# Second pass, first part: linear layer of three own graphs, its input kept in DRAM

## The edit

Graph 0 is handled as before. For the own graphs at places 8, 16 and 24 the first pass only stores y to DRAM (`y_own`, 1,032 columns a partition). After the last graph's input has been used, SyncE loads all three y into the room of `hid`, and the second pass turns them (`p.oturn`), copies them (`p.otake`), multiplies them by W0 (`p.olin`), copies the product, adds the bias on GpSimd (`p.obias`) and stores `pre_bn` (`p.ostore`), in its first part, between the steps of graph 0. Some of the filler matmuls go, in that part. The load of graph 1's input (`a.load:1`) waits for its store and comes later in SyncE's order, between the low parts of q and `a.putshift:0`, and `p.x1:1` on VectorE comes some steps later. In the diff, which is cut, `p.v0:0` and the like are steps of graph 0.

```diff
@@ ORDER["tensor"]
...
-p.flip:0 w.first:8 p.q0:0 p.q1:0 p.k0:0 p.k1:0 p.v0:0 p.v1:0 w.first:4 a.half00:0 w.first:2 a.half01:0 w.first:2
-a.half10:0 w.first:2 a.half11:0 w.first:2 a.half20:0 w.first:2 a.half21:0 w.first:2 a.half30:0 w.first:2 a.half31:0
-w.first:2 a.half40:0 w.first:2 a.half41:0 w.first:2 a.half50:0 w.first:2 a.half51:0 w.first:2 a.half60:0 w.first:2
-a.half61:0 w.first:2 a.half70:0 w.first:2 a.half71:0 w.first:3 a.shift:0 w.first:10 a.scores00:0 a.scores01:0
-w.first:1 a.scores10:0 w.first:3 a.scores20:0 a.scores11:0 w.first:2 a.values00:0 a.scores21:0 a.values01:0
...
+p.flip:0 p.oturn0:1 p.oturn1:1 w.first:3 p.q0:0 p.q1:0 p.k0:0 p.k1:0 p.v0:0 p.v1:0 p.olin00:1 p.olin01:1 a.half00:0
+p.olin10:1 a.half01:0 p.olin11:1 a.half10:0 p.olin20:1 w.first:1 a.half11:0 p.olin21:1 w.first:1 a.half20:0 p.olin30:1
+w.first:1 a.half21:0 p.olin31:1 w.first:1 a.half30:0 p.oturn0:2 w.first:1 a.half31:0 p.oturn1:2 w.first:1 a.half40:0
+p.olin00:2 w.first:1 a.half41:0 p.olin01:2 w.first:1 a.half50:0 p.olin10:2 w.first:1 a.half51:0 p.olin11:2 w.first:1
+a.half60:0 p.olin20:2 w.first:1 a.half61:0 p.olin21:2 w.first:1 a.half70:0 p.olin30:2 w.first:1 a.half71:0 p.olin31:2
+w.first:1 a.shift:0 p.oturn0:3 p.oturn1:3 p.olin00:3 p.olin01:3 p.olin10:3 p.olin11:3 p.olin20:3 p.olin21:3 p.olin30:3
+p.olin31:3 w.first:2 a.scores00:0 a.scores01:0 w.first:1 a.scores10:0 w.first:3 a.scores20:0 a.scores11:0 w.first:2
+a.values00:0 a.scores21:0 a.values01:0 a.scores30:0 w.first:1 a.scores31:0 w.first:4 a.scores41:0 a.scores40:0
+w.first:3 a.values10:0 a.values11:0 a.scores50:0 w.first:5 a.scores60:0 a.scores51:0 w.first:4 a.values20:0
...
@@ ORDER["scalar"]
...
-p.rows:0 p.norm:0 p.flipc:0 p.qhigh:0 p.khigh:0 p.vc:0 a.shiftc:0 a.exp00:0 a.exp10:0 a.exp01:0 a.exp11:0 a.exp20:0
...
+p.rows:0 p.norm:0 p.flipc:0 p.otake0:1 p.otake1:1 p.qhigh:0 p.khigh:0 p.vc:0 p.otake2:1 p.otake3:1 p.otake0:2
+p.otake1:2 p.otake2:2 p.otake3:2 p.otake0:3 p.otake1:3 a.shiftc:0 p.otake2:3 p.otake3:3 a.exp00:0 a.exp10:0 a.exp01:0
...
@@ ORDER["gpsimd"]
...
-p.rstd:0 a.bias:0 a.mask0:0 a.mask1:0 p.rstd:1 a.mask2:0 a.mask3:0 a.mask4:0 a.mask5:0 a.mask6:0 a.mask7:0 b.rstd:0
...
+p.rstd:0 a.bias:0 p.obias:1 p.obias:2 p.obias:3 a.mask0:0 a.mask1:0 p.rstd:1 a.mask2:0 a.mask3:0 a.mask4:0 a.mask5:0
...
@@ ORDER["sync"]
...
-a.load0:0 a.load:0 a.load1:0 p.sortkh:0 a.load:1 b.load:0 p.sortkl:0 p.sortqh:0 a.load0:1 p.sortql:0 a.putshift:0
-p.sortkh:1 p.sortkl:1 p.sortqh:1 a.load1:1 p.sortql:1 a.load0:2 a.load:2 b.load:1 a.putshift:1 a.load1:2 p.sortkh:2
...
+a.load0:0 a.load:0 a.load1:0 p.sortkh:0 b.load:0 p.sortkl:0 p.sortqh:0 a.load0:1 p.sortql:0 p.ostore:1 a.load:1
+a.putshift:0 p.ostore:2 p.ostore:3 p.sortkh:1 p.sortkl:1 p.sortqh:1 a.load1:1 p.sortql:1 a.load0:2 a.load:2 b.load:1
...
+        y_own = nc.dram_tensor("y_own", [OWN - 1, P, T * YC], f32, kind="Internal").ap()
...
+        y_late = [hid[:, :, :].rearrange("p a n -> p (a n)")[:, i * T * YC:(i + 1) * T * YC].rearrange("p (t d) -> p t d", t=T)
+                  for i in range(OWN - 1)]
+        yT_late = hsq[:, 0:2, :]
+        o_late = [t[:, 2:4, :].rearrange("p a (b d) -> p (a b) d", d=D) for t in (p3T, hsq)]
+        bias_late = p3T[:, 0:2, :].rearrange("p a (b d) -> p (a b) d", d=D)
...
+            def store_y(o, g):
+
+                sp.wait_ge(*y_ok.upto(g, T))
+                sp.wait_ge(*r_ok.upto(g, 1))
+                sp.dma_start(y_own[o - 1], y_s[:, g % 2].rearrange("p t d -> p (t d)")).then_inc(y_out.sem, 16)
...
-            first_pass(sp, [(ABUF, load_at), (ABUF, load_x), (1, load_first), (0, for_own(store_res)), (-2, for_own(store_o)),
-                            (0, load_rest)])
-
-
-            sp.wait_ge(own_o_out.sem, OWN * 16)
+            first_pass(sp, [(ABUF, load_at), (ABUF, load_x), (1, load_first), (0, for_own(store_res)), (-2, for_first(store_o)),
+                            (0, load_rest), (-1, for_later(store_y))])
+
+            sp.wait_ge(y_out.sem, (OWN - 1) * 16)
+            sp.wait_ge(*c_h_ok.upto(G - 1, 1))
+
+
             sp.wait_ge(own_res_out.sem, OWN * 16)
+            for i in range(OWN - 1):
+                sp.dma_start(y_late[i].rearrange("p t d -> p (t d)"), y_own[i]).then_inc(late_y_in[i].sem, 16)
+
+            def store_late(g):
+
+                sp.wait_ge(*late_o_ok.upto(g - 1, 1))
+                sp.dma_start(own(pre_bn, g), o_late[g % 2]).then_inc(own_o_out[g].sem, 16)
 
             def load_a(g):
 
+                sp.wait_ge(*own_o_out[g].upto(0, 1))
...
+            def late_bias_add(g):
+
+                if g == 1:
+                    pool.wait_ge(bias_ok.sem, 2)
+                pool.wait_ge(*late_y_in[g - 1].upto(0, 1))
+                if g > 1:
+                    pool.wait_ge(*late_o_ok.upto(g - 2, 1))
+                nc.gpsimd.tensor_tensor(bias_late, b0_s[:, None, :].broadcast_to([P, T, D]),
+                                        y_late[g - 1][:, :, D:D + 1].broadcast_to([P, T, D]), ALU.mult).then_inc(late_bias.sem, 1)
+                pool.wait_ge(*late_bias.upto(g - 1, 1))
+                pool.wait_ge(*late_copied.upto(g - 1, 4))
+                nc.gpsimd.tensor_tensor(o_late[g % 2], o_late[g % 2], bias_late, ALU.add).then_inc(late_o_ok.sem, 1)
...
+                        if t == 0 and g - 2 in OWN_AT[1:]:
+                            act.wait_ge(*y_out.upto(OWN_AT.index(g - 2) - 1, 1))
...
+            def take_late(i):
+
+                def f(g):
+                    act.wait_ge(*late_filled.upto(g - 1, i + 1))
+                    if i < 2:
+                        dst, src = yT_late[:, :, i * K * P:(i + 1) * K * P], bank[i][:, :].rearrange("p (k n) -> p k n", k=K)
+                    else:
+                        if i == 2 and g > 2:
+                            act.wait_ge(*own_o_out[g - 2].upto(0, 1))
+                        dst, src = o_late[g % 2][:, K * (i - 2):K * (i - 1), :], bank[i - 2][:, :].rearrange("p (t d) -> p t d", d=D)
+                    nc.scalar.activation(dst, src, ACT.Copy).then_inc(late_copied.sem, 1)
+                return f
...
+                    if n == 0 and g == 0:
+                        act.wait_ge(*late_bias.upto(OWN - 2, 1))
...
-            first_pass(pe, [(-1, add_gram(2)), (1, bias_shift), (-1, for_own(own_turn(2))), (0, aggregate(0)),
-                            (0, aggregate(1)), (0, aggregate(2)), (0, aggregate(3)), (0, for_own(own_turn(0))),
-                            (-1, for_own(own_turn(3))), (2, degree_sum), (-1, for_own(own_linear(0))), (-1, add_gram(3)),
-                            (0, add_gram(0)), (0, add_gram(1)), (0, for_own(own_turn(1))), (-1, for_own(own_linear(1)))])
+            first_pass(pe, [(-1, add_gram(2)), (1, bias_shift), (-1, for_first(own_turn(2))), (0, aggregate(0)),
+                            (0, aggregate(1)), (0, aggregate(2)), (0, aggregate(3)), (0, for_first(own_turn(0))),
+                            (-1, for_first(own_turn(3))), (2, degree_sum), (-1, for_first(own_linear(0))), (-1, add_gram(3)),
+                            (0, add_gram(0)), (0, add_gram(1)), (0, for_first(own_turn(1))), (-1, for_first(own_linear(1)))])
...
+            def late_free(g, i):
+
+                pe.wait_ge(*late_y_in[g - 1].upto(0, 1))
+                if i >= 2:
+                    pe.wait_ge(*late_copied.upto(g - 1, i))
+                elif g > 1:
+                    pe.wait_ge(*late_copied.upto(g - 2, i + 3))
+                elif i == 1:
+                    pe.wait_ge(bn_rows_in.sem, 1)
+
+            def late_turn(q):
+
+                def f(g):
+                    late_free(g, q)
+                    for j in range(2):
+                        for k in range(K):
+                            i = nc.tensor.transpose(bank[q][:, (K * k + j) * P:(K * k + j + 1) * P],
+                                                    y_late[g - 1][:, 2 * q + j, k * P:(k + 1) * P], ident[:, :])
+                    i.then_inc(late_filled.sem, 1)
+                return f
+
+            def late_linear(t, k):
+
+                q, j = divmod(t, 2)
+
+                def f(g):
+                    if t % 2 == 0 and k == 0:
+                        late_free(g, q + 2)
+                    i = nc.tensor.matmul(bank[q][:, j * D:(j + 1) * D], yT_late[:, k, t * P:(t + 1) * P], w0_s[:, k, :],
+                                         start=k == 0, stop=k == K - 1)
+                    if t % 2 and k == K - 1:
+                        i.then_inc(late_filled.sem, 1)
...
+                    if g == 0:
+                        pe.wait_ge(*late_copied.upto(OWN - 2, 4))
```

More of the change, by code:

```diff
@@ L67 @@
[L67 to L81, removed]
@@ new lines @@
+b.agg0:0 a.nat3:1 b.agg1:0 a.nat4:1 w.first:8 a.nat5:1 b.hid0:0 b.hid1:0 a.nat6:1 b.hid2:0 b.hid3:0 a.nat7:1 w.first:2
+b.hid5:0 a.shift:1 w.first:11 a.scores00:1 a.scores01:1 w.first:2 a.scores10:1 b.hid4:0 a.scores20:1 a.scores11:1
+w.first:2 a.values00:1 a.scores21:1 a.values01:1 a.scores30:1 b.hid6:0 b.hid7:0 a.scores31:1 a.scores40:1 a.values10:1
```

(74 more changed lines are left out.)

75 lines of the change are left out of this document (32 added, 43 removed).

## The computation

```python
# layer 0
h = relu(layernorm(x))
A_hat = dis[:, :, None] * (adj + I) * dis[:, None, :]      # dis = rowsum(adj + I) ** -0.5
out = A_hat @ (h @ W0.T + b0)
x = x + relu((out - mean(out)) * rsqrt(var(out) + eps) * bn_w + bn_b) + res_w * h   # mean, var over 32 * 512 rows
# layer 1: 8-head attention masked by adj;  layer 2: GIN (adj @ h, MLP 256-1024-256 with rmsnorm)
# layer 3: 4-head graph attention;  each on relu(layernorm(x)), added to x
```

## The kernel as it stood

| | us |
|---|---|
| median of 3 runs | 888.73 (886.18 to 890.19) |
| the profiled execution, its own time | 887.79 |
| span of its slowest core, shown below | 885.7 |
| spans of the 8 cores | 879.6 to 885.7 |

### One profiled run, no edit

One profiled execution on the slowest core, in us unless ns is written; L12 is line 12 of the kernel. 1 busy time (PEld: TensorE's weight loads), 2 busy tenths in 40 slices (PEclk: granted clock), 3 DMA queues, 4 the chain that ended last, 5 costly groups with the idle time before them and its releaser, 6 DMA issues.

```text
span 885.7 us, 13706 instructions; the slowest of 8 cores (879.6 to 885.7 us)
## 1 busy us (share of the span) xinstructions
PE 821.3 (93%) x4884; PEld 666.7 (75%) x4884; DVE 625.6 (71%) x1271; ACT 471.0 (53%) x847; POOL 378.3 (43%) x438
## 2 busy tenths in 40 slices
PE   0999999999999999998998999999998999899987
...
POOL 4557755775777572105421660338302562122000
PEclk9999999999999999998999999999998998997999
DMA  8557864554665540082045004400081001000000
GB/s 231 160 174 248 232 196 151 184 170 167 176 183 167 167 143 1 25 205 57 1 113 173 1 1 105 110 1 0 1 207 55 2 1 38 34 1 1 24 0 24
DMA packets 55427, 87.08 MB, mean 98 GB/s; under 512 B 4896, under 2 KB 26272, under 8 KB 55360
## 3 DMA queue, kind: packets, MB, share of 16 engines
...
## 4 chain that ended last, share of the span: by engine, by line
PE 66%; DVE 7%; POOL 7%; ACT 6%; issue 5%; SPq 4%; DMA 4%; POOLq 0%; DVEq 0%; ACTq 0%
PE pair L1572 17%; PE bank L1840 6%; PE obank L1583 5%; PE obank L1767 5%; PE bank L1907 4%; PE pair L1547 4%; PE bank L1547 4%; PE bank L1583 3%; PE bank L1557 2%; PE bank L1796 2%; PE pair L1753 2%; ACT pT L910 2%; SPq L603 2%; PE bank L1612 2%; DMA hid<-in_x 1%
## 5 line engine op out<-in xcount | busy, mean ns | idle before, releaser
L774 POOL TENSOR_TENSOR pT<-pT,node_edge 128x1024 f32<-128x1024 f32 x32 | 72.6, 2275 | 106.0 <-ACT pT L910 106.0
L1572 PE MATMUL pair<-wqkv_room,q_parts 128*128 128x258 f32 x768 | 97.4, 286 | 2.2 <-DVE wqkv_room L1112 2.2
L1572 PE MATMUL pair<-w_room,k_parts 128*128 128x258 f32 x768 | 96.9, 286 | 0.0
L1572 PEld LDWEIGHTS pair<-wqkv_room,q_parts 128*128 128x128 f32 x768 | 94.4, 192 | 2.3 <-issue 2.3
L856 ACT ACTIVATE y_s<-pair,diag 128x257 f32<-128x257 f32 x128 | 56.7, 466 | 73.1 <-PE pair L1572 72.7
L1572 PEld LDWEIGHTS pair<-w_room,k_parts 128*128 128x128 f32 x768 | 94.0, 190 | 0.0
L1334 DVE TENSOR_REDUCE minus_max<-pair 128x2 f32<-128x1024 f32 x64 | 75.0, 1215 | 19.4 <-PE pair L1726 19.2
L910 ACT ACTIVATE pT<-pair 128x1024 f32<-128x1024 f32 x64 | 64.1, 1024 | 45.5 <-PE pair L1753 29.2
L1583 PE MATMUL obank<-y_s 128*128 128x258 f32 x256 | 79.9, 394 | 0.0
L1323 DVE TENSOR_TENSOR pT<-pT,node_edge 128x1024 f32<-128x1024 f32 x32 | 52.5, 1654 | 36.9 <-ACT pT L910 36.9
L677 POOL TENSOR_TENSOR diag<-diag,minus_half 128x8 f32<-128x8 f32 x32 | 60.3, 1885 | 35.5 <-DVE diag L1097 28.6
...
## 6 DMA issues: line engine op xcount, KB each, us to landing
pT<-in_adjT SPq DMA_DIRECT2D x44, 512.0 KB, 5.6
hid<-in_x SPq DMA_DIRECT2D x32, 512.0 KB, 7.5
p3T<-in_adjT SPq DMA_DIRECT2D x20, 512.0 KB, 6.4
a_at<-in_adjT SPq DMA_DIRECT2D x8, 512.0 KB, 4.7
...
b_at<-in_adjT SPq DMA_DIRECT2D x8, 512.0 KB, 6.2
...
x_res<-hid SPq DMA_DIRECT2D x4, 512.0 KB, 6.3
```

The costliest lines, as they stand in the source:

```text
L774: nc.gpsimd.tensor_tensor(half, half, node_edge[:, 0:2, :], ALU.mult).then_inc(a_masked[0].sem, 1)
L1572: i = nc.tensor.matmul(agg_sum[t], c_parts[g % 2][:, a, k, t * P:(t + 1) * P], c_hs_parts[g % 2][:, b, k, :], start=k == 0 and n == 0, sto ...
```

## Timing with the edit

Change in run time: -0.44%.

| | before | changed |
|---|---|---|
| median of 20 runs, us | 889.55 | 885.58 |
| ratio, 95% interval | | 0.9956 (0.9942 to 0.9970) |
| span of the profiled execution's slowest core, us | 885.7 | 883.2 |

That is 3.9 us (889.55 x 0.0044). In some executions, whatever the kernel, some cores show a lower granted clock throughout and take longer; the ratios and the times under Experiments leave such executions out, and two profiles that caught one (VectorE's order alone, and the late rstd) are read on cores 2, 3, 6 and 7, which show none of it. From the page of the changed kernel: the line of busy times, the granted clock in tenths in 40 slices, and the chain of waits by line (L1643 and L1654 are the first pass's aggregation and Gram matrix, which were L1572 and L1583).

A forecast was written before the change was run, and what follows sets the result against it. TensorE was taken to set the first pass's pace, and SyncE's order to be what is not hidden in the second. 888.7 - 13.0 + 5 = 880.7 us; predicted 880.5, range 875 to 888.

The forecast's parts named there:

- The gain in the statistics pass: First pass, on TensorE's chain: three own graphs' extra work, 4.35 us each, leaves the pass, -13.0 us.
- the 5 forecast: Start of the second pass: scores 5 us later, one load landing (5.6 us) ahead of the shift row, less a little slack.
- TensorE's moved work is hidden: Second pass: about 13 us of moved TensorE work goes where fillers stand and where TensorE waits for other engines.
- GpSimd's last bias: Second pass, ahead of graph 0's first mask: said to fit in the 5 us delay of the scores.
- SyncE's order: Second pass: graph 1's store, its landing and two loads stand ahead of the shift row; not hidden, scores 5 us later.
- a help without a price: Second pass: graph 1's loads, 1,024 KB, no longer run ahead of q's low parts; no size given.

The follow-up runs named there:

- VectorE's order alone: The kernel before with only VectorE's new order (b.prepare, two masks, then p.x1:1), linear layers left in the statistics pass: 893.65 us, one run.
- the late rstd: The changed kernel with p.rstd:1 moved on GpSimd from behind mask 1 to behind mask 3: 881.7 us, ratio 0.9911 to the kernel before.

## Looking back

### Why the forecast was wrong: the gain was right, the price in graph 0's attention was not

The forecast was 880.5 us (its sum, 888.7 - 13.0 + 5, gives 880.7): 13.0 us out of the statistics pass, 5 us given back where the second pass begins. Measured are 885.6 us, 3.9 us below before and not 8. The time lies in the range given, 875 to 888, but the gain is less than half of the forecast.

**The gain in the statistics pass held.** It was worked out as the extra time of an own graph, 4.35 us on a TensorE that never waits, times three. At the end of the statistics pass GpSimd's operation on the batch norm's columns came 13.2 us earlier (339.8 us and not 353.0), and TensorE reached the first half-row product of graph 0 at 365.0 us and not 378.3: 13.3 us.

**The main cause of the small outcome is a step without a price in the forecast.** On VectorE the batch norm and statistics of graph 1's input (p.x1:1, 5.6 us) had run in the 12.2 us that were free between the last row maximum of graph 0 and its first mask. The moved layer's graph 1 has its product stored in DRAM and loaded again before that step can run, and the change puts the step behind b.prepare (13.3 us) and two masks; it began 10.8 us after its input had landed. On GpSimd, p.rstd:1 still stands between masks 1 and 2. It waits 7.8 us for those statistics, masks 2 and 3 wait behind it, and TensorE waits 3.5 us for the masks. From the second half of the first values to those of heads 2 and 3 it took 12.3 us and not 7.4. The diff shows p.x1:1 in its new place, and the forecast put no price on it. The kernel before with that order of VectorE alone and no linear layer moved shows it: the same wait of 7.8 us on GpSimd, 13.0 us and not 7.4, and the stretch from the first half-row product to the values of heads 4 and 5 6.6 us longer (58.6 against 52.0). The changed kernel lost 9.9 there, of its 13.3. With VectorE's old order put back in the changed kernel it lost 6.5, so 3.4 of the 4.9 us by which the loss passed the 5 forecast went with it. The old order has p.x1:1 ahead of the masks and b.prepare behind them; no run moved one without the other, so their shares are not known.

**About 2 of those us are TensorE's clock.** After the 3.5 us of standing, the granted clock was 0.55 in the stretch of the 16 products of heads 2 and 3, close to the lower of the two levels (1.2 and 2.4 GHz), and they took 6.48 us; at 1.00 they took 3.65. The next values came 10.2 us later and not 8.2. With VectorE's old order put back in the changed kernel the engine did not stand there (0.4 us ahead of these products, which took 3.65), and 8.2 was back. The Trainium skill, in "TensorE: Matmul & The Clock Gate", section "What's actually happening", has it that the clock is throttled by default and that activity releases it; this trace agrees, with 0.55 after the wait and 1.00 without it.

**"TensorE's moved work is hidden" was wrong by some 2.5 us.** The forecast looked for idle time on TensorE and did not set the new work against VectorE's pace. In the row-maximum stretch a pair of half-row products (0.43 us), two matmuls of the linear layer (0.63) and one filler (0.23) make 1.29 us, and the maximum that they feed 1.15 to 1.22; before, TensorE came round in 1.1. Sixteen times the difference is about 2 us, and from the first half-row product to the shift it took 21.4 us (core 6) where it had taken 19.4 (core 2). The scores came 29.0 us after the first half-row product and not 26.5. The last products of the layer, which follow the shift, end just as the scores begin (392.67 and 392.96 us), so they are on the path as well, and so is TensorE's standing for ScalarE's copies between them, twice 0.8 us. GpSimd's last bias, taken to fit in the delay, held the first mask for 1.1 us (core 6: the exponential was there at 394.66 us, the mask began at 395.79).

**SyncE's order was named rightly and mis-sized.** Five us were forecast for store, landing and loads ahead of the shift row. In the changed kernel the row went out as soon as ScalarE had copied it on six of the eight cores (on core 6 at 388.45 us, the loads having gone out at 386.80 and 387.19), and 0.9 and 2.1 us later on the other two. The whole delay of the scores was 2.5 us. On four cores TensorE's own work covers it; on the other four TensorE stood 0.3 to 3.1 us behind its fillers before the scores, most on the two with the late row. What the forecast named as a help without a price, the loads of graph 1 no longer ahead of q's low parts, was one: those parts, which the scores had waited for on every core (1.8 to 5.7 us), landed in 5.3 us and not 8.3, and no core waited for them. The order is real all the same: with the 14 fillers out and VectorE's old order, the row maxima ended earlier and the scores did not come earlier, because the row was issued at 391.88 us, behind a store that took from 382.73 to 391 us and two loads.

**No one move gives the loss back.** VectorE's order put back made the stretch 3.4 us shorter (time by 0.9933 of before, 0.9903 to 0.9963, against 0.9956 for the change), p.rstd:1 moved behind GpSimd's masks 3.6 us. In the first VectorE waited 9.3 us for graph 1's loads; in the second ScalarE waited 3.55 us for the rstd. With graph 1 reading another, ready input (so that its output is another's) the statistics were done in time and the stretch still took 58.2 us, for the moved copies, products and bias then held the scores and the first mask. What is left, about 6 us over the kernel before in every variant, lies in the layer's chain (product, copy, bias, store, load) or in the place of its store, and no run tells which. In every kernel with the moved layer SyncE issues graph 1's store behind q's parts: on core 6 of the changed kernel 6.4 us after the product with its bias was ready (374.88 and 381.25 us), and 5.8 to 7.7 us after it on core 6 of the variants. No run issued it earlier, the chain's parts were not measured one by one, and no run had the moved layer for fewer graphs. The variants' ratios (0.9895 to 0.9933) overlap, so their order among themselves is open.
